# Scale factors of five layer norms applied after the products instead of before them; narrow copies in two slices

## The diff under test

Five norms (ahead of the feed-forward parts of L1, L2 and L3 and of the attention parts of L2 and L3) write only the centred rows (for L3's attention times gamma), and compute their factor y, and y/2, y squared and half of that, into columns of `norm_scales` afterwards. The factor is multiplied in by the readers of the products: the rotation of keys and queries (its two passes of product and sum become `scalar_tensor_tensor`), ACT's copy of the values, the scaling of gate and up in L3, the argument of the tanh and the product with up in L2, and the last addition to `h` in L1's feed-forward part. L3's attention norm has two moments before and one after; the second follows from the variance of the first. ACT's magnitude and narrow copy of a ternary tile are two slices. The run lengths in `ORDER` are new on all three engines from the first entries on (not shown). The diff leaves out where `late` is passed on and the switch to the old form where a norm has no late factor.

```diff
+        class LateScale:
+            def __init__(self, n):
+                self.at = norm_scales[:, 4 * n:4 * n + 4]
+                self.y, self.half, self.square, self.half_square = (self.at[:, i:i + 1] for i in range(4))
+                self.done = norm_scaled.mark()
...
+                if n.late:
+                    yield from self.centred(e)
+                    return
                 if n.kind in ("ln", "ln_rms"):
...
+            def centred(self, e):
+                n, l = self.n, self.n.late
+                x, tmp, mean, var = newton[:, 0, 0:1], newton[:, 2, 0:1], mv[:, 0:1], mv[:, 1:2]
+                if n.vectors:
+                    e.wait_ge(*n.vectors.arrived)
+                if n.out_free:
+                    e.wait_ge(*n.out_free)
+                if n.kind == "ln_rms":
+                    e.scalar_tensor_tensor(out=n.out, in0=n.src, scalar=mean, in1=n.vectors.at[0], op0=ALU.subtract, op1=ALU.mult
+                                           ).then_inc(normed.sem, 1)
+                elif n.by_group:
+                    e.tensor_scalar(interleaved(n.out), by_group_of(n.src), mean, None, ALU.subtract).then_inc(normed.sem, 1)
+                else:
+                    e.tensor_scalar(n.out, n.src, mean, None, ALU.subtract).then_inc(normed.sem, 1)
+                def step(i):
+                    i.then_inc(in_order.sem, 1)
+                    e.wait_ge(*in_order.mark())
+                step(e.tensor_scalar(x, var, LN_EPS, None, ALU.add))
+                rsqrt(e, l.y, x, tmp)
+                if n.kind == "ln_rms":
+                    step(e.tensor_scalar(x, var, l.y, l.y, ALU.mult, ALU.mult))
+                    step(e.tensor_scalar(x, x, n.eps2, None, ALU.max if n.eps2 < 1e-20 else ALU.add))
+                    rsqrt(e, l.half, x, tmp)
+                    step(e.tensor_tensor(l.y, l.y, l.half, ALU.mult))
+                step(e.tensor_scalar(l.half, l.y, 0.5, None, ALU.mult))
+                e.tensor_scalar(l.square, l.y, l.y, None, ALU.mult)
+                e.tensor_scalar(l.half_square, l.half, l.y, None, ALU.mult).then_inc(norm_scaled.sem, 1)
+                yield
+                e.wait_ge(*l.done)
...
                     e.wait_ge(*self.tmp_free)
-                e.tensor_tensor(self.tmp[:, 0:nh * d].rearrange("p (n j) -> p n j", j=d // 2),
-                                self.view().rearrange("p (n j) -> p n j", j=d // 2),
-                                bc(consts[f"cos_{self.name}"][:, :], 1, 2 * nh), ALU.mult).then_inc(in_order.sem, 1)
+                turned = self.tmp[:, 0:nh * d].rearrange("p (n j) -> p n j", j=d // 2)
+                cos, x = bc(consts[f"cos_{self.name}"][:, :], 1, 2 * nh), self.view().rearrange("p (n j) -> p n j", j=d // 2)
+                if self.late:
+                    e.wait_ge(*self.late.done)
+                    i = e.scalar_tensor_tensor(out=turned, in0=x, scalar=self.late.y, in1=cos, op0=ALU.mult, op1=ALU.mult)
+                else:
+                    i = e.tensor_tensor(turned, x, cos, ALU.mult)
+                i.then_inc(in_order.sem, 1)
                 in_order.mark()
                 if self.out_free:
...
+                def both(to):
+                    if self.late:
+                        return e.scalar_tensor_tensor(out=to, in0=o, scalar=self.late.y, in1=tm, op0=ALU.mult, op1=ALU.add)
+                    return e.tensor_tensor(to, o, tm, ALU.add)
                 if self.in_place:
                     e.tensor_tensor(self.view(), o, tm, ALU.add).then_inc(roped.sem, 1)
                 elif dp != d:
-                    e.tensor_tensor(tm, o, tm, ALU.add).then_inc(in_order.sem, 1)
+                    both(tm).then_inc(in_order.sem, 1)
...
-                e.copy(o, self.bank[0:T, 0:self.n].rearrange("p (n j) -> p n j", j=self.d)
-                       ).then_inc(v_copied.sem, 1)
+                v = self.bank[0:T, 0:self.n].rearrange("p (n j) -> p n j", j=self.d)
+                if self.late:
+                    e.wait_ge(*self.late.done)
+                    e.activation(o, v, ACT.Copy, scale=self.late.y).then_inc(v_copied.sem, 1)
+                else:
+                    e.copy(o, v).then_inc(v_copied.sem, 1)
...
+                    if self.late:
+                        e.wait_ge(*self.late.done)
+                    e.activation(self.e, g, ACT.Tanh, scale=self.late.half if self.late else 0.5).then_inc(gated.sem, 1)
...
-                    e.tensor_tensor(self.g[:, :], g, gs, ALU.mult).then_inc(hid_scaled.sem, 1)
+                    e.wait_ge(*self.late.done)
+                    e.scalar_tensor_tensor(out=self.g[:, :], in0=g, scalar=self.late.y, in1=gs, op0=ALU.mult, op1=ALU.mult
+                                           ).then_inc(hid_scaled.sem, 1)
                     yield
                     e.wait_ge(*self.upped[1])
-                    e.tensor_tensor(self.u[:, :], u, us, ALU.mult).then_inc(hid_scaled.sem, 1)
+                    e.scalar_tensor_tensor(out=self.u[:, :], in0=u, scalar=self.late.y, in1=us, op0=ALU.mult, op1=ALU.mult
+                                           ).then_inc(hid_scaled.sem, 1)
                     g, u = self.g[:, :], self.u[:, :]
...
-                half = combine[:, c:c + 1] if self.kind == "moe" else 0.5
+                half = combine[:, c:c + 1] if self.kind == "moe" else self.late.half_square if self.kind == "silu_rms" else 0.5
...
+                elif kind == "relu2":
+                    e.wait_ge(*self.up.late.done)
+                    i = e.scalar_tensor_tensor(out=h[:, :], in0=acc, scalar=self.up.late.square, in1=h[:, :], op0=ALU.mult, op1=ALU.add)
...
+                yield
                 e.copy(self.job.set.w, self.job.w).then_inc(t_narrow.sem, 1)
...
-        n = Norm(h[:, :], D, xT, written)
                       lambda c: Slab(stores["L1_pr"][:, c * SLAB:(c + 1) * SLAB], pr_done), n)
-        n = Norm(h[:, :], D, xT, written)
+        n = Norm(h[:, :], D, xT, written, late=1)
         written = attention("L2", 2, 16, n, h, c=256, ck=128)
-        n = Norm(h[:, :], D, xT, written, by_group=True)
...
-        n = Norm(h[:, :], D, xT, written, "ln_rms", vec, 1e-24 / D)
+        n = Norm(h[:, :], D, xT, written, "ln_rms", vec, 1e-24 / D, late=3)
-        n = Norm(h[:, :], D, xT, written)
+        n = Norm(h[:, :], D, xT, written, late=4)
```

More of the change, by code:

```diff
@@ L162, in build @@
         vbuf = sb("vbuf", [T, D])
+        norm_scales = sb("norm_scales", [T, 5 * 4])
         low_kv, low_q = sb("low_kv", [T, 341]), sb("low_q", [T, 256])
@@ L236, in build @@
         normed = signal("normed")
+        norm_scaled = signal("norm_scaled")
         normed_turned = signal("normed_turned")
@@ L402, in rsqrt @@
                 e.wait_ge(*in_order.mark())
+        class LateScale:
[3 more added lines that the diff above has]
+                self.done = norm_scaled.mark()
         class Norm:
             def __init__(self, src, width, dst, written, kind="ln", vectors=None, eps2=None, in_place=False, at=0,
-                         by_group=False):
+                         by_group=False, late=None):
                 self.src, self.width, self.dst, self.kind, self.written = src, width, dst, kind, written
@@ L413, in __init__ @@
                 self.out = src if in_place else norm_buf.ap[:, 0:width]
-                self.by_group = by_group
+                self.by_group, self.late = by_group, LateScale(late) if late is not None else None
                 self.out_free = None if in_place else norm_buf.free
@@ L578, in build, with __init__ @@
         class Heads(Step):
-            def __init__(self, name, rows_step, dst, nh, c0=0, head_weight=None):
+            def __init__(self, name, rows_step, dst, nh, c0=0, head_weight=None, late=None):
+                self.late = late
                 self.a, self.name, self.rows, self.dst = ATTN[name], name, rows_step, dst
@@ L642, in dve @@
                 else:
-                    e.tensor_tensor(o, o, tm, ALU.add).then_inc(roped.sem, 1)
+                    both(o).then_inc(roped.sem, 1)
         class HeadsTurn(Step):
@@ L673, in build, with __init__ @@
         class Values(Step):
-            def __init__(self, src, depth, slab, n, ready, name):
+            def __init__(self, src, depth, slab, n, ready, name, late=None):
+                self.late = late
                 self.src, self.depth, self.slab, self.n, self.ready = src, depth, slab, n, ready
@@ L954, in rows_of, with head_rows @@
             return [results[t] for t in range(len(jobs))]
-        def head_rows(name, w, g, nh, dst, src, depth, ready, c=D, head_weight=None):
+        def head_rows(name, w, g, nh, dst, src, depth, ready, c=D, head_weight=None, late=None):
             kc = -(-depth // P)
@@ L961, in rows_step, with value_rows @@
                 return Rows([(src, depth, slab.by_depth(c), 0, c)], [slab], [ready], square=head_weight is not None, copied=False)
-            return rows_step, lambda r: Heads(name, r, dst, nh, head_weight=head_weight)
```

(25 more changed lines are left out.)

## The program it belongs to

```python
h = h + L1_ffn(layernorm(h))     # relu(x @ fc.T)**2 @ proj.T, int5 weights
h = h + L2_attn(layernorm(h))    # 32 heads of 16, rotary
h = h + L2_ffn(layernorm(h))     # silu(gate) * up, rms norm, ternary weights
h = h + L3_attn(layernorm(h))    # x / norm(x) * sqrt(512) * gamma first; rotary
h = h + L3_ffn(layernorm(h))     # silu(g * gate_s) * (u * up_s), @ down, * down_s
# layernorm(x) = (x - mean) / sqrt(var + 1e-5)
```

## Where the time went without the edit

| | |
|---|---|
| time, median of 3 (lowest to highest) | 834.18 us (834.14 to 837.26) |
| profiled execution, its own time | 834.76 us |
| its span, slowest of 8 cores | 832.9 us (829.4 to 832.9) |
| busy PE / DVE / ACT | 672.5 / 679.7 / 607.1 us |
| chain that ended last: DVE / PE / ACT | 42% / 37% / 11% |
| DVE busy in 200 to 300 us, and in 790 to 833 us | 97.2 of 100, and 13.45 of 43 us |
| PE's granted clock in 750 to 790 us, and in 790 to 833 us | 0.70, and 0.91 |
| magnitude and narrow copy on ACT (L1676, L1677), on the chain at 601.29 us | 1.92 and 1.80 us |

### One profiled run, no edit

How to read it: one execution, slowest core, us unless ns; L and a number is a source line. 1 busy time by engine, 2 the same in 40 slices (tenths; PEclk the granted TensorE clock), 3 DMA queues, 4 the chain that set the end, 5 groups by cost and what they waited for, 6 DMA issues and landing times.

```text
span 832.9 us, 9174 instructions; the slowest of 8 cores (829.4 to 832.9 us)
## 1 busy us (share of the span) xinstructions
PE 672.5 (81%) x3283; PEld 325.3 (39%) x3283; DVE 679.7 (82%) x911; ACT 607.1 (73%) x632; POOL 18.8 (2%) x37
## 2 busy tenths in 40 slices
PE   3997897966875798999879889857987597957788
PEld 1333432322331343443334343324446464633343
DVE  4699999999999999889879879996868978664232
ACT  4999889899989989889999999965565564300110
POOL 4400000000000000000000000000000000000000
PEclk9999999998989899799999999996998688987689
DMA  7951031440330053246336444518889544696120
GB/s 207 327 170 51 20 132 54 158 142 1 96 99 0 0 138 103 70 131 190 105 111 169 120 141 121 162 67 236 241 209 254 177 142 80 159 300 208 39 76 9
DMA packets 41468, 108.57 MB, mean 130 GB/s; under 512 B 12064, under 2 KB 21072, under 8 KB 35792
## 3 DMA queue, kind: packets, MB, share of 16 engines
q1 hardware_dynamic: 16560, 77.58, 32.2%
q10 hardware_dynamic: 24864, 30.41, 12.6%
HBM read 96.28 MB, written 11.70 MB: 130 GB/s over the span
## 4 chain that ended last, share of the span: by engine, by line
DVE 42%; PE 37%; ACT 11%; issue 7%; DMA 2%; ACTq 0%; DVEq 0%
DVE errs L1517 17%; PE bank L1070 8%; ACT w_err L1498 5%; PE bank L1196 5%; PE half L1473 5%; PE half L1480 5%; PE half L1070 2%; PE bank L549 2%; PE bank L928 2%; ACT w_int L1435 2%; DVE compact L753 2%; PE half L1470 1%; DVE w_ratio L1393 1%; PE half L1714 1%; DVE masked L749 1%
## 5 line engine op out<-in xcount | busy, mean ns | idle before, releaser
L1517 DVE TENSOR_REDUCE errs<-w_err 128x32 f32<-128x2048 f32 x128 | 286.9, 2278 | 25.6 <-ACT w_err L1498 25.1
L1498 ACT ACTIVATE w_err<-half 128x1024 f32<-128x1024 f32 x256 | 253.8, 1060 | 31.9 <-PE half L1480 18.0
L1435 ACT ACTIVATE w_int<-w_ratio 128x2048 uint8<-128x2048 f32 x120 | 233.9, 1950 | 3.4 <-DVE w_ratio L1393 3.4
L1473 PE MATMUL half<-w_int,w_err 128*128 128x512 fp8e4 x480 | 149.2, 393 | 59.1 <-ACT w_err L1498 58.9
L1480 PE MATMUL half<-w_int,w_err 128*128 128x512 fp8e4 x512 | 157.9, 391 | 0.7 <-DVE w_int L1444 0.7
L1473 PEld LDWEIGHTS half<-w_int,w_err 128*128 128x128 bf16 x480 | 36.9, 99 | 151.7 <-ACT w_err L1498 120.7
L1480 PEld LDWEIGHTS half<-w_int,w_err 128*128 128x128 bf16 x512 | 51.3, 100 | 71.0 <-issue 16.0
L1070 PE MATMUL bank<-slab,xT 128*80 128x352 f32 (+1 forms) x176 | 65.3, 508 | 1.0 <-ACT xT L507 1.0
L549 PE MATMUL bank<-slab,xT 128*80 128x512 f32 (+4 forms) x128 | 50.1, 522 | 3.3 <-ACT vbuf L707 1.8
L928 PE MATMUL bank<-slab,oT 128*80 128x512 f32 x88 | 43.3, 622 | 1.5 <-ACT oT L863 1.5
L1196 PE MATMUL bank<-slab,hidT 128*80 128x512 f32 (+1 forms) x86 | 41.3, 601 | 0.0
(11 more groups left out here) (260 smaller groups left out, 971.0 us busy)
## 6 DMA issues: line engine op xcount, KB each, us to landing
w_nat<-in_n_L_gu ACTq DMA_DIRECT2D x8, 1024.0 KB, 7.5
slab<-in_moe_d SPq DMA_DIRECT2D x8, 768.0 KB, 5.1
slab<-in_moe_g SPq DMA_DIRECT2D x8, 704.0 KB, 4.9
slab<-in_moe_u SPq DMA_DIRECT2D x8, 704.0 KB, 5.2
slab<-in_L0a_wq SPq DMA_DIRECT2D x4, 1024.0 KB, 15.3
slab<-in_L0a_wo SPq DMA_DIRECT2D x4, 1024.0 KB, 5.9
slab<-in_L0f_wq SPq DMA_DIRECT2D x4, 1024.0 KB, 5.2
slab<-in_L0f_wo SPq DMA_DIRECT2D x4, 1024.0 KB, 7.2
```

The source lines that it names most:

```text
L1435: e.activation(c.r, c.job.v, ACT.Relu, bias=QMAX, scale=-1.0 / c.n).then_inc(q_placed.sem, 1)
L1473: e.matmul(bank, take, c.before.r[:, part].bitcast(F8), start=False, stop=True, skip_group_check=True)
L1498: e.activation(c.d[:, half * HALF:(half + 1) * HALF], halves[half][:, :], ACT.Square, bias=-c.lacks * c.n).then_inc(q_sq.sem, 1)
L1517: e.tensor_reduce(c.job.errs[:, c.k, :], by_group(c.d), AX, ALU.add).then_inc(q_read.sem, 1)
```

## Expected

Bound by one dependent chain: last addition to h, norm, transposition, copy, products. 834.2 - 13.2 (norms) + 2 (busier DVE) - 1 (split) + 1 (clock), about 823 us; with the new order 822, range 816 to 829 in 8 of 10 cases.

## On the chip

The edit saved 2.4% of the run time.

| | before | changed |
|---|---|---|
| time, median (lowest to highest) | 834.16 us (834.09 to 837.26) | 815.05 us (813.27 to 853.67) |
| ratio, 95% interval | | 0.9755 (0.9716 to 0.9794) |
| profiled execution, its own time | 834.76 us | 813.27 us |
| its span | 832.9 us | 811.5 us |

A forecast was written before the change was run, and what follows sets the result against it.

The forecast's parts named there:

- Five norms lie on the chain: All five norms: work between variance and row writing leaves the chain, 7.6 us for four, 5.6 for L3's attention, together 13.2.
- The denser end: At the kernel's end, less waiting may get a lower granted clock and give back 1 us.
- the factor's columns: L3's attention norm: about 4.5 us of added DVE work falls into its 5.16 us wait for first products, costing nothing.
- the first three factors: First three norms, beside the quantisation: 1.9 us saved each, but busier DVE partly returns as later ternary steps, 2 us.
- The split of the narrow copy: Ternary conversion on ACT: a short copy of the layers gets in 1.8 us earlier where one waits; 1 us off.
- The new order: Run lengths of slices: likelier to fit the new steps than not, so 822 us in place of about 823.

## Afterwards

### Why the prediction was right on the norms' passes, and wrong on the clock and the order

The change brought 19.1 us (834.2 to 815.1 us); forecast were 12, with a range of 816 to 829 us. The main cause is the one forecast: five norms no longer compute their scale factor ahead of the rows that the products wait for. With the new run lengths kept and the five norms put back, the kernel took 828.6 us, so the factors bring 13.4 of the 19.1 us (the changed kernel's time is known to about 1.5 us). The other 5.7 us are the new run lengths. Step by step:

- *Five norms lie on the chain; a plain one gives 1.9 us, L3's attention norm 5.6 us.* Right as to when the rows are written, at all five. From the last addition to the start of the norm's rows the trace has 1.8 us where it had 7.4, and 1.7 or 1.8 where it had 3.6. The products behind follow by as much at four of the five; ahead of L2's feed-forward part they start 7.6 us after the addition with the new run lengths, whether the factor is late or not, as ACT's copy to `xT` stands behind a pass of the quantisation. For L3 the step holds in full: with only L3's two factors moved, on top of the new run lengths, the time falls from 828.6 to 817.8 us, of which the passes are 7.5.
- *The denser end may get a lower granted clock and give back 1 us.* Wrong, and in the wrong direction. Less waiting of PE gave it more clock. With the new run lengths and the old norms, after a 4.3 us wait for the last norm, the granted clock was 0.50 in the transposes and 0.63 in the first 16 products, which took 7.66 us; with the late factor, after a 2.3 us wait, it was 1.00 and 0.74, and they took 6.65 us, on every core. The transposes went from 0.80 to 0.50 us. That is 1.3 us of the last part's 3.3. That PE's waiting does it was shown by a kernel with the old norms whose PE multiplied the identity by itself through both waits: 823.0 us against 828.5, 16 products in 4.96 us at a clock of 1.00. The two moved factors in L3 were worth 10.8 us together and not 7.5; of these 3.3 us the traces have 2.7 in L3's two parts. The same effect stands in L1's feed-forward part: its first four products took 1.94 us at a clock of 1.00 after a wait of 0.56 us, and 3.04 us at one of 0.62 after a wait of 2.53 us.
- *In L3 the factor's columns fall into DVE's wait for the first products and cost nothing.* True only while these products run at half clock. Where they ran at full clock (with only L3's two factors moved), DVE was still on the columns, and PE waited 1.62 us for the rotated keys.
- *Beside the quantisation the first three factors bring 5.7 us less 2.* Somewhat too high: 2.7 us (4.2 at most), with the new run lengths. With the run lengths of before they bring nothing (all five factors moved: 824.8 us, with L2 ending at 739.1 us against 738.4). Ahead of L2's feed-forward part DVE then ran the factor's columns, two conversion steps, and only then the pass that splits the transposed rows for the products; so these started 0.65 us later, although the rows had been written 1.6 us earlier.
- *The split of the narrow copy brings 1 us.* Too high: with both passes in one slice again the kernel took 814.96 us, against 815.05 us.
- *The new order fits the new steps, 1 us.* Mis-sized: 5.7 us, and not because it fits them, as it brings these with the old norms too. It takes the layers' products from behind the last conversion: before, 33 gate and up products and 12 of the down matrix followed its start ahead of the last multiplication of gate and up on DVE, and 19.3 us passed from that start to L2's last addition; now 12 products follow and 12.8 us pass. Nothing in the prediction stood for this, as it looked only at norms; the chain of waits before showed these products at 719 to 729 us, all on PE, beside and behind the last conversion, which ended at 719.7 us and not at about 700.

So the terms that failed are the clock's (a loss of 1 us forecast; a gain of 3.3 us in L3 alone, taking all of the excess over the passes as the clock's) and the order's (1 us forecast, 5.7 measured); they were mis-sized by about 9 us together, and the smaller gains of the first three factors and the split made up for 2 of them. What the new run lengths changed in the first 570 us (3.2 us in the trace, with a scatter of about 2) was not taken apart.

### What to carry to other kernels

A factor that only scales rows can be put behind the product: what counts is the time to the rows that the next product reads, not DVE's total, which rose. Where several engines work in a fixed order, freeing one step beside other work brought nothing by itself here, until the steps that stood between it and its reader were moved too; look at what each engine on the way has queued first, the freed one included. And when a wait ahead of matmuls changes, price the matmuls behind it at the clock that they will get: here a 2 us shorter wait ahead of the last part was worth 3.3 us.

### What the hardware showed that was not expected

Useless work made the kernel faster: 103 transpositions of the identity through two waits took 5.5 us off (828.5 to 823.0 us; 4.0 to 5.3 us by the ratios), though no work of DVE or ACT was changed. A filling that left 2.9 and 5.5 us of the waits empty took nothing off (829.0 us). The gain from a shorter wait is not always the same either: the first 16 products of L3's attention part took 6.8 us in the profile of the changed kernel (3.70 for the first eight), and 3.8 us in that of the kernel with only L3's factors moved, after the same wait of 2.71 us. It differs between the cores of one execution too: in the changed kernel L3's attention part took 46.5 us on three cores and 44.0 us on the other five, where the eight products behind the first eight took 1.89 us in place of 3.1. What decides it was not tested.
